# Latent attention on eight cores: the probabilities of eight long units are turned by transposing DMAs instead of TensorE

## The edit

Units 17, 19, ..., 31 (the long ones of the last 16) are split before they are turned. ScalarE casts the whole row of probabilities from SBUF to fp16 (`prob_highs`), VectorE subtracts (`prob_lows`), and one transposing DMA on the SyncE queue turns both halves. The halves are written over the unit's masked scores, so `masked_scores` two long units later waits for the DMA. The high and low parts of a unit now share one buffer. ScalarE rounds the output weights of the even heads from 16 on instead of from 12 on, and the order of the steps is rewritten on every engine, in the start of the kernel also.

```diff
+BY_DMA = [long and hg >= 2 for long, hg in zip(LONG, HEADS_OF)]
+MOVES_BEFORE = [sum(BY_DMA[:u]) for u in range(UNITS + 1)]
...
-ACT_HEADS = range(12, NH, 2)
+ACT_HEADS = range(16, NH, 2)
...
+    pt_long = [sb(f"pt_long{i}", [P, 2 * S], F16) for i in range(2)]
...
+    half_long, half_short = [[w[:, :].bitcast(F16) for w in masked] for masked in (sm_long, sm_short)]
...
+        def probs_moved(u):
+            both = 2 * (GROUP[u] + 1) * P
+            sp.wait_ge(half_done, MOVES_BEFORE[u] + 1)
+            if (v := alike_before(u, 2)) is not None:
+                sp.wait_ge(pv_ready, v + 1)
+            sp.dma_start_transpose(turned_of(u)[:, 0:both].rearrange("p (b q) -> p b q", q=P), rows_of(u)[:, 0:both]).then_inc(moved_of(u), 16)
...
+        load_gate_rows(); load_wv(0); load_wv(1); load_wo(0); load_wo(1); probs_moved(17); load_wv(2); probs_moved(19)
+        load_wo(2); probs_moved(21); load_wo(3); probs_moved(23); load_wo(4); probs_moved(25); load_wo(5); probs_moved(27)
+        load_wv(3); load_wo(6); probs_moved(29); probs_moved(31); load_wo(7); store(0); store(1); stored()
...
         def weighted_latents(u):
...
+            if BY_DMA[u]:
+                pe.wait_ge(moved_of(u), 16 * moves_until(u))
+                for b in range(g + 1):
+                    blk = slice(b * P, (b + 1) * P)
+                    pe.matmul(dst, hi[:, blk], v_parts[:, b, 0:KL], start=b == 0, stop=False)
+                    pe.matmul(dst, hi[:, blk], v_parts[:, b, KL:2 * KL], start=False, stop=False)
+                for b in range(g + 1):
+                    mm = pe.matmul(dst, lo[:, b * P:(b + 1) * P], v_parts[:, b, 0:KL], start=False, stop=b == g)
+                mm.then_inc(pv_ready, 1)
+                return
...
         def softmax_exp(u):
...
             if (v := alike_before(u, 2)) is not None:
-                act.wait_ge(pt_ready, CHUNKS_BEFORE[v + 1])
+                if BY_DMA[v]:
+                    act.wait_ge(half_done, MOVES_BEFORE[v] + 1)
+                else:
+                    act.wait_ge(pt_ready, CHUNKS_BEFORE[v + 1])
...
+        def prob_highs(u):
+            probs, hi = unit_buffers(u)[2], halves_of(rows_of(u), u)[0]
+            act.wait_ge(probs_ready, u + 1)
+            act.copy(hi, probs[:, 0:(GROUP[u] + 1) * P]).then_inc(half_hi, 1)
...
         def masked_scores(u):
...
             if (v := alike_before(u, 2)) is not None:
-                dve.wait_ge(probs_ready, v + 1)
+                if BY_DMA[v]:
+                    dve.wait_ge(moved_of(v), 16 * moves_until(v))
+                else:
+                    dve.wait_ge(probs_ready, v + 1)
...
+        def prob_lows(u):
+            probs, (hi, lo) = unit_buffers(u)[2], halves_of(rows_of(u), u)
+            dve.wait_ge(half_hi, MOVES_BEFORE[u] + 1)
+            dve.tensor_tensor(lo, probs[:, 0:(GROUP[u] + 1) * P], hi, ALU.subtract).then_inc(half_done, 1)
```

More of the change, by code:

```diff
@@ L53 @@
 LONG = [g >= NT // 2 for g in GROUP]
-CHUNKS_BEFORE = [sum(g // 4 + 1 for g in GROUP[:u]) for u in range(UNITS + 1)]
+BY_DMA = [long and hg >= 2 for long, hg in zip(LONG, HEADS_OF)]
+MOVES_BEFORE = [sum(BY_DMA[:u]) for u in range(UNITS + 1)]
+CHUNKS_BEFORE = [sum(g // 4 + 1 for g, moved in zip(GROUP[:u], BY_DMA) if not moved) for u in range(UNITS + 1)]
 def alike_before(u, back):
@@ L61, in alike_before, with buffer_of, moves_until @@
     return alike[-back] if len(alike) >= back else None
+def buffer_of(u):
+    return sum(LONG[v] == LONG[u] for v in range(u)) % 2
+def moves_until(u):
+    return sum(BY_DMA[v] and LONG[v] == LONG[u] and buffer_of(v) == buffer_of(u) for v in range(u + 1))
 PACK_MAIN, PACK_TAIL, PACK_K, PACK_PE = QUAD * P, QUAD * QT, QUAD * KL, 2 * QUAD * ROPE
@@ L179, in build @@
     p_short = [sb(f"p_short{i}", [P, BANK]) for i in range(2)]
[L180 to L183, removed]
+    pt_long = [sb(f"pt_long{i}", [P, 2 * S], F16) for i in range(2)]
+    pt_short = [sb(f"pt_short{i}", [P, 2 * BANK], F16) for i in range(2)]
+    half_long, half_short = [[w[:, :].bitcast(F16) for w in masked] for masked in (sm_long, sm_short)]
     row_min, row_sum, row_rcp = sb("row_min", [P, UNITS]), sb("row_sum", [P, UNITS]), sb("row_rcp", [P, UNITS])
@@ L255, in build @@
     scores_ready, masked_ready, probs_ready, rcp_ready = [sem(n) for n in ("scores_ready", "masked_ready", "probs_ready", "rcp_ready")]
+    half_hi, half_done = sem("half_hi"), sem("half_done")
+    moved_long = [sem(f"moved_long{i}") for i in range(2)]
+    moved_short = [sem(f"moved_short{i}") for i in range(2)]
+    wo_hi_act = sem("wo_hi_act")
     pt_ready, pt_hi, pt_done, pv_ready, o_taken = [sem(n) for n in ("pt_ready", "pt_hi", "pt_done", "pv_ready", "o_taken")]
@@ L265, in unit_buffers, with halves_of, turned_of, rows_of @@
     def unit_buffers(u):
-        b = sum(LONG[v] == LONG[u] for v in range(u)) % 2
+        b = buffer_of(u)
         if LONG[u]:
-            return ps_long, sm_long[b], p_long[b], pt_hi_long[b], pt_lo_long[b]
-        return ps_short, sm_short[b], p_short[b], pt_hi_short[b], pt_lo_short[b]
+            return ps_long, sm_long[b], p_long[b]
+        return ps_short, sm_short[b], p_short[b]
+    def halves_of(w, u):
+        width = (GROUP[u] + 1) * P
+        return w[:, 0:width], w[:, width:2 * width]
+    def turned_of(u):
+        return (pt_long if LONG[u] else pt_short)[buffer_of(u)]
+    def rows_of(u):
+        return (half_long if LONG[u] else half_short)[buffer_of(u)]
+    def moved_of(u):
+        return (moved_long if LONG[u] else moved_short)[buffer_of(u)]
     def latent_sum(u):
@@ L704, in _ @@
[L704 to L707, removed]
+        warm_up(8); key_weight_means(); row_transposes(0); keep_warm(5, 0); row_transposes(1); row_transposes(2)
@@ new lines, in _ @@
+        weighted_latents(14); weighted_latents(15); scores(20); prob_transposes(16); value_products(1); scores(21)
+        output_product(0); attended_transposes(7); scores(22); output_product(1); scores(23); output_product(2)
+        weighted_latents(16); weighted_latents(17); prob_transposes(18); output_product(3); output_product(4)
+        value_products(2); prob_transposes(20); attended_transposes(8); scores(24); scores(25); weighted_latents(18)
+        weighted_latents(19); output_product(5); output_product(6); output_product(7); attended_transposes(9); scores(26)
@@ new lines, in _ @@
+        prob_transposes(22); output_product(8); scores(27); value_products(3); weighted_latents(20); weighted_latents(21)
+        output_product(9); output_product(10); attended_transposes(10); scores(28); output_product(11); scores(29)
+        weighted_latents(22); weighted_latents(23); prob_transposes(24); output_product(12); output_product(13)
+        attended_transposes(11); scores(30); output_product(14); prob_transposes(26); value_products(4); output_product(15)
+        prob_transposes(28); weighted_latents(24); weighted_latents(25); scores(31); value_products(5); attended_transposes(12)
@@ new lines, in _ @@
+        output_product(16); output_product(17); weighted_latents(26); prob_transposes(30); weighted_latents(27); gate_product()
+        attended_transposes(13); output_product(18); output_product(19); weighted_latents(28); weighted_latents(29)
+        output_product(20); attended_transposes(14); output_product(21); weighted_latents(30); weighted_latents(31)
+        output_product(22); attended_transposes(15); value_products(6); output_product(23); value_products(7)
+        output_product(24); output_product(25); output_product(26); output_product(27); last_products(0); last_products(1)
@@ new lines, in _ @@
+        softmax_exp(1); queries_taken(3); prob_parts(0); prob_parts(1); softmax_exp(2); key_rope_columns(1); key_squares(1)
+        softmax_exp(3); query_columns_taken(3); query_weights_taken(4); key_scales(1); attended_rows(0); prob_parts(2)
+        prob_parts(3); attended_rows(1); queries_taken(4); softmax_exp(4); attended_columns(0); keys_taken(1)
+        query_weights_taken(5); attended_rows(2); softmax_exp(5); prob_parts(4); attended_rows(3); query_columns_taken(4)
+        softmax_exp(6); prob_parts(5); attended_columns(1); softmax_exp(7); queries_taken(5); softmax_exp(8); prob_parts(6)
@@ new lines, in _ @@
+        prob_parts(7); attended_rows(4); attended_rows(5); query_weights_taken(6); attended_columns(2); softmax_exp(9)
+        prob_parts(8); attended_rows(6); attended_rows(7); query_columns_taken(5); softmax_exp(10); prob_parts(9)
+        attended_columns(3); queries_taken(6); mask_numbers(0); softmax_exp(11); prob_parts(10); attended_rows(8)
+        mask_numbers(1); softmax_exp(12); attended_rows(9); prob_parts(11); attended_columns(4); query_columns_taken(6)
+        query_weights_taken(7); softmax_exp(13); attended_rows(10); attended_rows(11); prob_parts(12); mask_numbers(2)
@@ new lines, in _ @@
+        attended_columns(5); mask_numbers(3); prob_parts(13); softmax_exp(14); queries_taken(7); softmax_exp(15)
```

(40 more changed lines are left out.)

142 lines of the change are left out of this document (38 added, 104 removed).

## The computation

```python
# x: 1024 x 512; 32 heads; latents of 64 numbers (KV_LORA), rope of 64, values of 128
q = _rms_norm(x @ wq_a.T, q_norm_w) @ wq_b.T          # q_nope 128, q_pe 64 per head, q_pe turned by rope
kv = x @ wkv_a.T                                      # kv_c 64, k_pe 64, k_pe turned by rope
kv_up = _rms_norm(kv_c, kv_norm_w) @ wkv_b.T          # k_nope 128 and v 128 per head
scores = (einsum('bshd,bthd->bhst', q_nope, k_nope) + einsum('bshd,btd->bhst', q_pe, k_pe)) * scale
probs = softmax(where(causal, scores, min))
s = einsum('bhst,bthd->bshd', probs, v).reshape(b, s, NH * V_DIM) @ wo.T
g = _silu(xn @ W_deq.T + bias)                        # W_deq: dequantised 512 x 512
x = x + s * g                                         # attention is on xn = _layernorm(x)
```

## The kernel as it stood

| what | before |
|---|---|
| median of two runs | 147.39 us (147.28 to 147.5) |
| profiled execution: its time | 146.41 us |
| its span on the slowest core | 144.6 us |
| TensorE busy (share of the span) | 136.1 us (94%) |
| VectorE | 110.4 us (76%) |
| ScalarE | 99.9 us (69%) |
| GpSimd | 88.6 us (61%) |
| TensorE busy in 100 to 132 us | 32.00 of 32 us |
| DMA share in 84 to 132 us, by stretches of 8 us | 0.60, 0.51, 0.75, 0.41, 0.48, 0.38 |
| weight pieces, 1 MB each, from issue to landing | 5.3 us median |
| granted TensorE clock | 1.00 of full speed on seven cores, 0.997 on one |

### Profiler output for the unedited kernel

One profiled execution on the slowest core, in us unless ns is written; L12 is line 12 of the kernel. 1 busy time (PEld: TensorE's weight loads), 2 busy tenths in 40 slices (PEclk: granted clock), 3 DMA queues, 4 the chain that ended last, 5 costly groups with the idle time before them and its releaser, 6 DMA issues.

```text
span 144.6 us, 3476 instructions; the slowest of 8 cores (141.4 to 144.6 us)
## 1 busy us (share of the span) xinstructions
PE 136.1 (94%) x1227; PEld 119.7 (83%) x1227; DVE 110.4 (76%) x274; ACT 99.9 (69%) x263; POOL 88.6 (61%) x95
## 2 busy tenths in 40 slices
PE   7979989999899999989999969999999999999991
PEld 7969878898789798889989948889898898588890
DVE  0354599979997999989999759999558848865552
ACT  4043536477898989889989757675588979766530
POOL 4000697486939810399992039879883857799920
PEclk9999999999999999999999999999999999999999
DMA  4999979999999994000000994527660846160002
GB/s 139 158 324 315 334 244 256 285 320 317 306 261 317 338 302 120 0 5 0 0 9 18 291 287 129 177 118 227 231 272 5 279 113 265 18 267 9 5 0 73
DMA packets 6385, 25.78 MB, mean 178 GB/s; under 512 B 736, under 2 KB 1248, under 8 KB 4832
## 3 DMA queue, kind: packets, MB, share of 16 engines
q1 hardware_dynamic: 6368, 25.56, 56.5%
HBM read 25.30 MB, written 0.26 MB: 177 GB/s over the span
## 4 chain that ended last, share of the span: by engine, by line
PE 61%; POOL 11%; DVE 10%; DMA 10%; issue 3%; ACT 3%; SPq 1%; POOLq 0%; DVEq 0%
PE ps_t L577 7%; DMA wo_raw<-wo_t 5%; PE ps_y L459 5%; PE ps_y L461 5%; PE ps_y L460 4%; DMA own<-x_own 4%; POOL x_t L1169 4%; PE ps_gap L518 4%; POOL x_t L1172 4%; PE ps_long L459 3%; PE ps_long L612 2%; PE ps_gap L526 2%; PE ps_long L461 2%; PE ps_long L460 2%; PE ps_pv L596 2%
## 5 line engine op out<-in xcount | busy, mean ns | idle before, releaser
L925 DVE TENSOR_TENSOR pt_lo_long<-ps_t,pt_hi_long 128x512 f16<-128x512 f32 (+3 forms) x32 | 17.3, 583 | 5.7 <-ACT pt_hi_long L781 5.3
L1162 POOL TENSOR_TENSOR wo_lo<-wo_raw,wo_hi 128x512 fp32r<-128x512 f32 x11 | 14.6, 1345 | 11.6 <-DVE wo_hi L951 8.7
L781 ACT CAST pt_hi_long<-ps_t 128x512 f16<-128x512 f32 (+3 forms) x32 | 14.8, 514 | 4.4 <-PE ps_t L577 4.2
L910 DVE CUSTOM_DVE_ANT_0 sm_long<-ps_long,causal 128x1024 f32<-128x1024 f32 (+3 forms) x16 | 16.2, 1012 | 0.9 <-PE ps_long L461 0.9
L763 ACT ACTIVATE p_long<-sm_long,row_min 128x1024 f32<-128x1024 f32 (+3 forms) x16 | 16.0, 997 | 0.4 <-DVE row_min L910 0.4
L577 PE MATMUL ps_t<-ident,p_long 128*128 128x128 f32 x104 | 14.5, 275 | 1.4 <-DVE pt_lo_short L925 1.4
L1137 POOL CAST b_hi<-pack 128x512 fp32r<-128x512 f32 x8 | 5.4, 676 | 14.5 <-DMA pack<-q_pack 14.1
L577 PEld LDWEIGHTS ps_t<-ident,p_long 128*128 128x128 f32 x104 | 11.8, 141 | 2.6 <-DVE pt_lo_short L925 1.9
L459 PE MATMUL ps_long<-k_hi,q_hi 128*128 128x512 f32 (+2 forms) x32 | 12.3, 385 | 0.0
L790 ACT ACTIVATE o_row<-ps_pv,row_rcp 128x64 f32<-128x64 f32 x32 | 9.1, 320 | 3.5 <-PE ps_pv L600 3.4
L461 PE MATMUL ps_long<-k_hi,q_lo 128*128 128x512 f32 (+2 forms) x32 | 11.3, 352 | 0.0
(11 more groups left out here) (282 smaller groups left out, 471.1 us busy)
## 6 DMA issues: line engine op xcount, KB each, us to landing
wo_raw<-wo_t SPq DMA_DIRECT2D x8, 1024.0 KB, 5.3
pack<-q_pack SPq DMA_DIRECT2D x8, 768.0 KB, 11.1
wv<-x SPq DMA_DIRECT2D x4, 256.0 KB, 6.2
x_t<-x_cols SPq DMA_DIRECT2D x4, 256.0 KB, 7.4
wo_raw<-x SPq DMA_DIRECT2D x4, 256.0 KB, 7.8
wo_raw<-w_scale SPq DMA_DIRECT2D x1, 1024.0 KB, 7.5
wo_raw<-w_zero SPq DMA_DIRECT2D x1, 1024.0 KB, 12.8
x_t<-w_int SPq DMA_DIRECT2D x1, 1024.0 KB, 15.5
```

What stands on the lines that cost most here:

```text
L781: act.copy(hi[:, c * BANK:c * BANK + width], ps_t[k % 2][:, 0:width]).then_inc(pt_hi, 1)
L910: dve.tensor_tensor_reduce(masked[:, 0:width], ps[:, start:start + width], causal[:, S - width:S], -SCALE, -MASKED, ALU.add, ALU.min, row_ ...
L925: dve.tensor_tensor(lo[:, cols], ps_t[k % 2][:, 0:width], hi[:, cols], ALU.subtract).then_inc(pt_done, 1)
L1162: pool.tensor_tensor(w_lo, w, f32(w_hi), ALU.subtract).then_inc(wo_done, 1)
```

## Expected

The prediction took TensorE to set the pace from 85 us on, with GpSimd's low halves limiting the gain: 147.4 - 5.7 (52 transposes gone) + 2.3 (lost to GpSimd) = 144.0 us, range 140.5 to 151.0.

## Timing with the edit

New time over old: 1.0303, so slower.

| | before | after |
|---|---|---|
| median | 147.34 us (146.61 to 149.19, 10 runs) | 151.53 us (151.04 to 152.79, 11 runs) |
| ratio, with its 95% interval | | 1.0303 (1.026 to 1.0346) |
| profiled execution, its time | 146.41 us | 151.18 us |
| span of the slowest core | 144.6 us | 149.4 us |
| first low half of the output weights starts | 85.16 us | 86.32 us |

The account below looks back on a forecast made before the run.

Parts of the forecast that it names:

- come back, by width about the same time again: One whole-unit cast and subtraction from SBUF take about the time of the PSUM chunks they replace, 8.2 and 9.3 us.
- TensorE sets the pace, and 5.7 us leave it: From 85 us on TensorE paces the kernel; 52 transposes of 0.109 us each leave it, 5.7 us.
- GpSimd limits the gain: From 85.2 to 138.15 us GpSimd must still make all 32 low halves, so 2.3 of the 5.7 us are lost.
- The transposing DMA: In units 17 to 31 a score buffer waits for its DMA, about 5 us expected, with 6.6 us of room.
- The way to slower that the prediction had ready: Transposing DMA takes 10 us, each unit waits 1.7 us, 13.6 in all: 155.3 us; slower by over 2%: 0.30.

## Looking back

### Why the prediction was wrong

The forecast was 144.0 us, faster, with a range up to 151.0 us; measured were 151.53 us, 0.5 us above that range, and a ratio of 1.0303.

**The main cause of the measured loss.** The change moves the subtraction that makes the fp16 low parts from PSUM to SBUF, so that VectorE reads both operands from SBUF while GpSimd makes low halves of output weights out of SBUF, and the two engines hold each other up. Three measurements show it. In the kernel before, with its own order and all its transposes, moving only the source of these 16 subtractions (with the wait that this needs) raised the time from 146.01 to 150.24 us, a ratio of 1.0282 (1.023 to 1.0333). The 16 instructions went from 8.6 to 18.3 us; the same pair of them took 3.04 us beside a low half and 0.89 us where GpSimd was idle. In the other direction, the changed kernel without its DMAs took 150.99 us, and with the eight subtractions left out as well 147.75 us: the ratio to the kernel before fell from 1.0299 to 1.0068. In the changed kernel itself a subtraction of 640 columns took 0.83 us with GpSimd idle and 1.90 us beside it, a low half beside a subtraction 2.13 us instead of 1.3 us, and VectorE is busy for 29.1 of the 30 us from 90 to 120 us, where it had been 23.6 us.

The size cannot be carried over from the first measurement, though its ratio is close to the 1.0303 of the change. There the subtractions cost VectorE 9.7 us more, in the changed kernel 1.9 us more and GpSimd about 3 us; and leaving the subtractions out takes away their own work too. That this contention is the larger part of the 3.0% rests on the fall from 1.0299 to 1.0068.

The granted clock is not the cause. In the changed kernel it fell to 0.67 and 0.65 of full speed in 87.5 to 90 and 90 to 92.5 us, which takes some 1.7 us of TensorE's work (an estimate, 2.5 x 0.33 + 2.5 x 0.35). But the four cores of that execution whose mean clock is 1.000 took 145.1 to 148.6 us, all eight cores of the kernel before 141.4 to 144.6 us, and the kernel before with the source moved lost its 2.8% at a clock of 0.996 or more on every core.

The Trainium skill states the mechanism in "SBUF — State Buffer", section "Who interferes with whom": a VectorE instruction with two SBUF inputs contends with a GpSimd instruction that reads SBUF, and does not with one that only writes it. The trace agrees: 0.87 us for a unit's two subtractions with one operand in PSUM, 3.04 us with both in SBUF, each beside GpSimd low halves.

**The step that failed.** The prediction said that the whole-unit cast and the whole-unit subtraction out of SBUF "come back, by width about the same time again". For ScalarE this holds: 7.1 us for eight casts, where 8.2 us had been put down for what went. For VectorE it does not: the subtraction was priced by its width alone, and what it does beside GpSimd was put at nothing. The subtractions took 10.5 us for 8.6 us (9.3 us had been put down), and GpSimd, for which the sum had no cost at all, was busy from 80 us on for 47.5 us instead of 43.4 us. With the subtractions left out GpSimd is back at 44.4 us, so about 3 us of its rise are theirs. VectorE's roundings of 84 to 120 us also rose, from 10.7 us (17 of them) to 14.9 us (18), and the sum did not hold that either; but they stay at 13.8 and 15.1 us in the two kernels without these subtractions, so this part is not the subtractions'. Those two kernels share the rewritten order with the changed one, which makes that order the likely reason; this is argued, not shown.

**TensorE sets the pace, and 5.7 us leave it.** The transposes went, and nothing came of it. With the transposing DMAs and the subtractions both left out and two VectorE steps put ahead, the kernel has TensorE's saving without those two costs and takes 147.44 us beside 146.50 us for the kernel before. So none of the 5.7 us arrives, although TensorE had been busy without a break from 100 to 132 us and the chain of waits ran through it. The sum took it that TensorE's work can be shortened by 5.7 us before another limit holds the kernel. One stood close behind: in this kernel GpSimd takes 54.1 us from its first low half to its last, against 53.0 us in the kernel before. This kernel runs in the rewritten order, however, so a cost of that order could hide a gain, and no run separates the two.

**GpSimd limits the gain.** The right engine was named and the size was wrong: 2.3 us were taken off for it, from 44.3 us of work and 8.7 us of gaps; the trace of the kernel before has 43.4 us of work and 9.6 us of gaps. From its first low half to its last, GpSimd needs its busy time and 9.4 to 10.0 us of gaps in seven of the eleven traces, the kernel before (53.0 us, 43.4 busy) and the changed one (57.1 us, 47.5 busy) among them; in the other four the gaps are 11.7 to 22.7 us. The prediction let it close 3.4 us of these gaps when TensorE runs ahead (5.7 less 2.3); in no trace did it close them. Nor is it the only limit: with six low halves left out of the changed kernel, 9.1 us less for GpSimd, the time fell only to 149.72 us, ratio 1.0252, because the gaps grew.

**The transposing DMA.** About 5 us was expected and 6.6 us thought to be room; measured were 4.4 us in the median and 7.3 us at most. The way to slower that the prediction had ready, 10 us for a DMA and 155.3 us, did not come about: with the DMAs taken out and the halves used unturned the kernel took 150.99 us, the same ratio. The time ended on the slower side for another reason than the one given.

**What stays open.** How the 3.2 us that the subtractions cost are split between VectorE's fullness and the longer instructions of GpSimd is not settled: with six roundings given to ScalarE and two VectorE steps put ahead VectorE was busy for 25.6 of 30 us and the ratio was 1.0273 (1.0201 to 1.0344), and with less work for GpSimd it was 1.0252 (1.021 to 1.0293), both in reach of the 1.0303; neither alone frees the path. What the rewritten order costs or gives by itself is open: no kernel had the new order with the transposes on TensorE. With the order of the kernel before and the new steps in the old places the kernel took 165.28 us, which is one placing only. What holds GpSimd's gaps near 10 us (the loads of 1 MB that wait for its progress, the ring of ten heads that waits for TensorE) was not taken apart. The kernel with low parts made from PSUM and the high parts turned by DMA was not tried.

### What to carry to other kernels

Before moving an operand of VectorE from PSUM to SBUF, look at what GpSimd does in that stretch: an elementwise operation with both inputs in SBUF beside a GpSimd operation on SBUF took up to 3.5 times as long (3.04 for 0.87 us), or left the delay to GpSimd (2.13 for 1.3 us), and with GpSimd idle it took no longer than out of PSUM (0.89 us). A busy share of 100% on one engine does not show that the engine is the limit; leave its work out, or leave out what replaces it, before counting on the gain. A wait that stands out in a trace can be worth nothing as long as the step behind it waits for another engine anyway.

### What the runs showed of the hardware

- The time of one and the same instruction, all of it counted as busy, depends on its neighbours: the same rounding of 128x512 from SBUF took 0.40 to 1.52 us in one trace, and GpSimd's low half of 128x512 took 1.27 to 2.25 us. A subtraction of 128x640 with both inputs in SBUF took 0.83 us with GpSimd idle and 1.90 us beside it.
- A transposing DMA of 128 rows of fp16, SBUF to SBUF, held SyncE's queue for 1.34 to 3.03 us and landed after 3.4 to 7.3 us in the changed kernel. In the run with the old order in front, where a load of 512 KB more stands just ahead of the first one, one held the queue for up to 4.85 us and took up to 10.1 us.
- The eight of them raised the DMA packets of a core from 6385 to 19952 and the bytes from 25.78 to 29.18 MB; with them left out of the changed kernel it has 6384 packets and 25.77 MB.
- TensorE's granted clock, 1.00 (2.4 GHz) throughout 80 to 120 us before, was 0.67 and 0.65 in 87.5 to 90 and 90 to 92.5 us after and 1.00 on both sides, so part of that time went at 1.2 GHz, after TensorE had been busy for 3.3 of the 7.5 us from 80 us. Before, it had been busy for 6.1 of these 7.5 us.
